# Half-loaded Toeplitz rows for one more pair of heads, and a new order of the adapter splits and of x's first split

## The diff under test

Pair 1 (heads 2 and 3) joins the pairs that load half of their rows. The warm-up matmuls go from 16 and 5 to 9 and 7. VectorE makes the low part of the first reversed x in two halves, the tables of K's second group between them. For the third group of K, ScalarE copies pair 1's Toeplitz table between the first sine and the other two. The two splits of the gate-up adapters (a_hi, a_lo) and the split of the first adapter rows (first_hi) stand elsewhere among the pieces of x and the weights.

```diff
@@ -74,7 +74,7 @@
 HALF = P // 2
 PAIRS = CH // 2
 NTT = 6
-WARM_UP = [16, 5]
+WARM_UP = [9, 7]
 
 AHEAD = 2
 SPLIT_PARTS = [(slice(0, 4), slice(0, C)), (slice(4, 6), slice(0, C)), (slice(6, 7), slice(0, C)),
@@ -90,7 +90,7 @@
 
 
 SHIFT = HALF // 2
-SHIFTED = [2, 3, 6, 7]
+SHIFTED = [1, 2, 3, 6, 7]
 
 TCUT_LAG = 4
 TCUT = TCUT_LAG * P + HALF
@@ -130,7 +130,6 @@
 A_AT = ("gu", 1, 2)
 TURNED_AT = ("gu", 1, 3)
 MASK_AFTER, SPLIT_AFTER = SLOTS + 3, SLOTS + 4
-A_SPLIT_AFTER = [SLOTS, SLOTS + 2]
 
 
 def gathered(i):
@@ -630,7 +629,7 @@
                           (d, q, i) == (C - 1, 1, 1))
 
             for n in range(PAIRS):
-                pe.wait_ge(s_xslo, (1, 3)[n // XP])
+                pe.wait_ge(s_xslo, 2 * (n // XP) + 2)
                 pe.wait_ge(s_ttlo, n + 2 if n else 1)
                 if n >= 6:
                     pe.wait_ge(s_x1, n - 5)
@@ -833,11 +832,13 @@
                 nc.scalar.activation(groups[g]["mag"][:, h - GROUPS[g].start, :], cst[:, CAB:CAB + 2 * NA], ACT.Exp,
                                      scale=s["dre"][:, h:h + 1]).then_inc(s_magA, 1)
 
-            def sines(g):
+            def sine(g):
+                act.wait_ge(s_arg, 2 * g + 1)
+                nc.scalar.activation(groups[g]["sin"], groups[g]["k"][:, :, 0:NA], ACT.Sin, scale=SIN_SCALE).then_inc(s_trig, 1)
+
+            def cosine_and_second_digit(g):
                 t = groups[g]
-                act.wait_ge(s_arg, 2 * g + 1)
                 scale, shift, quarter = (cst[:, x:x + 1] for x in (CSCALE, CSHIFT, CQUARTER))
-                nc.scalar.activation(t["sin"], t["k"][:, :, 0:NA], ACT.Sin, scale=SIN_SCALE).then_inc(s_trig, 1)
                 act.wait_ge(s_arg, 2 * g + 2)
                 nc.scalar.activation(t["trig"][:, :, 0:NA], t["trig"][:, :, 0:NA], ACT.Sin, bias=quarter, scale=-SIN_SCALE).then_inc(s_trig, 1)
                 nc.scalar.activation(t["e2"], t["e2"], ACT.Sin, bias=shift, scale=scale).then_inc(s_trig, 1)
@@ -873,10 +874,12 @@
             nc.scalar.activation(s["trig"][:, 0:CH], s["v"], ACT.Sin, scale=SIN_SCALE)
             nc.scalar.activation(s["trig"][:, CH:2 * CH], s["va"], ACT.Sin, bias=cst[:, CQUARTER:CQUARTER + 1],
                                  scale=-SIN_SCALE).then_inc(s_smallA, 1)
-            sines(0)
+            sine(0)
+            cosine_and_second_digit(0)
             xs_hi(0)
             store_k(0)
-            sines(1)
+            sine(1)
+            cosine_and_second_digit(1)
             for h in range(GROUPS[1].stop, MAGNITUDES_BEFORE):
                 magnitudes(h)
             store_k(1)
@@ -884,8 +887,9 @@
                 tt_hi(0, cols)
             for h in range(MAGNITUDES_BEFORE, CH):
                 magnitudes(h)
-            sines(EARLY)
+            sine(EARLY)
             tt_hi(1)
+            cosine_and_second_digit(EARLY)
 
             def piece_hi(i):
                 slot = i % SLOTS
@@ -947,18 +951,18 @@
             piece_hi(6)
             x_hi(2)
             piece_hi(7)
-            act.wait_ge(s_first, 16 * TB)
-            for tb in range(TB):
-                copy(hi0[tb][:, :], raw0[tb][:, :]).then_inc(s_firsthi, 1)
+            a_hi(0)
             x_hi(3)
             x_hi(4)
             piece_hi(8)
             piece_hi(9)
+            act.wait_ge(s_first, 16 * TB)
+            for tb in range(TB):
+                copy(hi0[tb][:, :], raw0[tb][:, :]).then_inc(s_firsthi, 1)
+            a_hi(1)
 
             for i in range(SLOTS, NP):
                 piece_hi(i)
-                if i in A_SPLIT_AFTER:
-                    a_hi(A_SPLIT_AFTER.index(i))
                 for u in range(UNITS):
                     if ahead_of(unit_end(u), u) == i:
                         gate_silu(u)
@@ -1134,10 +1138,11 @@
             dve.wait_ge(s_skip, 1)
             k_out(0)
             arguments_1(3)
-            xs_lo(0)
+            xs_lo(0, slice(0, 1))
             tables(1)
             arguments_2(1)
             k_out(1)
+            xs_lo(0, slice(1, 2))
             for cols in TPARTS:
                 tt_lo(0, cols)
             arguments_2(3)
@@ -1249,11 +1254,11 @@
             for tb in range(TB):
                 dve.wait_ge(s_firsthi, tb + 1)
                 sub(lo0[tb][:, :], raw0[tb][:, :], hi0[tb][:, :].bitcast(F32)).then_inc(s_firstlo, 1)
+            for tb in range(TB):
+                a_lo(tb)
 
             for i in range(SLOTS, NP):
                 piece_lo(i)
-                if i in A_SPLIT_AFTER:
-                    a_lo(A_SPLIT_AFTER.index(i))
                 for u in range(UNITS):
                     if ahead_of(unit_end(u), u) == i:
                         gated(u)
```

## The program it belongs to

```python
y = irfft(rfft(u * mask, n=2L) * rfft(kernel, n=2L))[..., :L]     # kernel: K[h, l], a sum of 64 exponentials per head
x = x + (y + u * mask * D) * mask                                  # u = x, (32, 64, 1024)
gate = x @ W_gate.T + 0.5 * (x @ A_gate[b].T) @ B_gate[b].T        # b: the adapter of the batch's token
up   = x @ W_up.T   + 0.5 * (x @ A_up[b].T)   @ B_up[b].T
act  = silu(gate) * up
x = x + act @ W_down.T + 0.5 * (act @ A_down[b].T) @ B_down[b].T
```

## Where the time went without the edit

| | |
|---|---|
| time of the profiled execution | 316.27 us |
| its span | 314.3 us (core 6) |
| spans of cores 0, 1, 4, 5 | 291.9, 291.7, 292.4, 290.2 us, mean granted clock 0.98 to 0.99 |
| spans of cores 2, 3, 6, 7 | 312.7, 311.7, 314.3, 313.6 us, mean granted clock 0.88 to 0.89 |
| TensorE busy | 288.1 us (92%) |
| VectorE, ScalarE, GpSimd busy | 171.1, 140.5, 70.7 us |

### Profiler output for the unedited kernel

One profiled execution on the slowest core, in us unless ns is written; L12 is line 12 of the kernel. 1 busy time (PEld: TensorE's weight loads), 2 busy tenths in 40 slices (PEclk: granted clock), 3 DMA queues, 4 the chain that ended last, 5 costly groups with the idle time before them and its releaser, 6 DMA issues.

```text
span 314.3 us, 3534 instructions; the slowest of 8 cores (290.2 to 314.3 us)
## 1 busy us (share of the span) xinstructions
PE 288.1 (92%) x1365; PEld 246.7 (78%) x1365; DVE 171.1 (54%) x284; ACT 140.5 (45%) x208; POOL 70.7 (22%) x76
## 2 busy tenths in 40 slices
PE   0287979869999999999999999999999999999995
PEld 0267969759788888888888888888888888888884
DVE  6876656856845559644764565357436543433021
ACT  6666713644704467534642544456234523322001
POOL 3606444630400538203600630020000000010000
PEclk9998998998888888888888888888889999999999
DMA  6477689426963487845965694574546354542004
GB/s 146 140 124 210 158 219 239 138 80 170 291 208 127 134 234 221 248 160 171 271 193 193 170 291 165 166 226 145 187 151 205 135 193 134 183 140 79 0 2 134
DMA packets 17841, 53.28 MB, mean 170 GB/s; under 512 B 3504, under 2 KB 5696, under 8 KB 17568
## 3 DMA queue, kind: packets, MB, share of 16 engines
q1 hardware_dynamic: 13600, 41.09, 43.1%
q0 software_dynamic: 3648, 11.67, 13.5%
q10 hardware_dynamic: 576, 0.30, 0.3%
HBM read 51.92 MB, written 1.12 MB: 169 GB/s over the span
## 4 chain that ended last, share of the span: by engine, by line
PE 75%; DMA 10%; ACT 4%; SPq 3%; DVE 2%; POOL 1%; issue 1%; DVEq 0%
PE banks L602 72%; DMA ttraw<-k_pad 5%; DMA raw<-wg 2%; DMA k_pad<-ksb 2%; PE banks L726 2%; SPq L491 1%; POOL agraw L527 1%; DMA first_raw<-bg,boff 1%; ACT tt L829 1%; SPq L468 1%; DVE agsplit L1120 1%; PE banks L733 1%; ACT agsplit L829 1%; SPq L487 1%; DVE tt L1120 0%
## 5 line engine op out<-in xcount | busy, mean ns | idle before, releaser
L1120 DVE TENSOR_TENSOR lo<-raw,hi 128x1024 fp32r<-128x1024 f32 (+1 forms) x82 | 94.3, 1159 | 84.8 <-ACT hi L829 83.9
L829 ACT ACTIVATE hi<-raw 128x1024 fp32r<-128x1024 f32 (+1 forms) x82 | 81.6, 1004 | 98.9 <-DMA raw<-wg 44.1
L602 PE MATMUL banks<-hi,xhi 128*128 128x512 f32 (+1 forms) x176 | 76.5, 434 | 3.0 <-ACT xhi L829 3.0
L602 PE MATMUL banks<-lo,xhi 128*128 128x512 f32 (+1 forms) x176 | 75.3, 428 | 0.0
L602 PE MATMUL banks<-hi,xlo 128*128 128x512 f32 (+1 forms) x176 | 53.6, 429 | 0.0
L602 PEld LDWEIGHTS banks<-hi,xhi 128*128 128x128 f32 x176 | 38.5, 219 | 9.6 <-ACT xhi L829 3.1
L602 PEld LDWEIGHTS banks<-hi,xlo 128*128 128x128 f32 x176 | 38.5, 219 | 7.0
L602 PEld LDWEIGHTS banks<-lo,xhi 128*128 128x128 f32 x176 | 38.5, 219 | 6.4
L602 PE MATMUL banks<-xs,tt 128*128 128x256 f32 (+11 forms) x256 | 37.6, 309 | 6.4 <-DVE tt L1120 4.9
L602 PEld LDWEIGHTS banks<-xs,tt 128*128 128x128 f32 x256 | 35.8, 202 | 8.3 <-issue 7.0
L602 PE MATMUL banks<-hi,acthi 128*128 128x512 f32 x88 | 36.7, 417 | 0.0
(11 more groups left out here) (149 smaller groups left out, 292.5 us busy)
## 6 DMA issues: line engine op xcount, KB each, us to landing
raw<-wg SPq DMA_DIRECT2D x40, 512.0 KB, 5.4
raw<-wd SPq DMA_DIRECT2D x22, 512.0 KB, 3.5
ttraw<-k_pad SPq DMA_DIRECT2D x6, 272.0 KB
raw<-wg SPq DMA_DIRECT2D x8, 192.0 KB, 5.7
ttraw<-k_pad SPq DMA_DIRECT2D x8, 140.0 KB, 5.4
xr<-xr SPq DMA_DIRECT2D x1, 1024.0 KB, 6.0
xt<-xt SPq DMA_DIRECT2D x1, 1024.0 KB, 8.8
xr<-xr SPq DMA_DIRECT2D x2, 256.0 KB
```

The lines of the kernel that those rows point to most:

```text
L602: return nc.tensor.matmul(out, w, x, start=start, stop=stop, skip_group_check=True)
L829: return nc.scalar.activation(out, in_, ACT.Copy)
L1120: return V.tensor_tensor(out, a, b, ALU.subtract)
```

## On the chip

Run time went down by 7.9%.

Measured side by side in ten executions each, the kernel before took 316.28 us in the median (315.42 to 317.2) and the changed kernel 311.45 us (290.98 to 315.66); the ratio is 0.9213, 95% interval 0.9186 to 0.9239. That ratio sets only the three executions of the changed kernel without a core at a granted clock of 0.81 (290.98 to 292.22 us) against the ten of the kernel before, all of which lie at 315 us or more, where the profiled one has four such cores.

A forecast was written before the change was run, and what follows sets the result against it. TensorE on its slowest core, busy for 92% of the span, was taken as the bound; 2.1 + 1.0 - 0.2, about 2.9 us, plus 0.6 us for half-clock stretches, gave 313.1 us, range 309.8 to 316.2.

The forecast's parts named there:

- the clock that was taken as given: TensorE on the slowest core: granted clock of 0.81 between 140 and 220 us, contained in the time the gains were taken from.
- The wait for x: First gate-up matmul: its 3.04 us wait for x's high part, until 69.39 us, shrinks; about 2.1 us come off.
- all such stretches: Half-clock stretches that follow TensorE's gaps: shorter gaps may spare some of them, counted as 0.6 us.
- filler: ScalarE before the first adapter rows: an adapter split fills its 3.48 us of idleness, with no gain of its own.
- The tables: Toeplitz tables in the convolution: K's store lands 1 us sooner and the 2.21 us wait at 46.28 us shrinks as much.
- the added copy: ScalarE, in front of pair 1's table: costs 1.11 us, two sines moved behind it pay back 0.9; net loss 0.2 us.
- Pair 4's table: Lands at 43.70 us after 4.41 us of idleness, behind a 4.54 us store of K expected 1 us sooner.
- Pair 1: Its table on ScalarE, at 26.27 us before the change: starts about 0.2 us later because of the added copy.
- 264 KB at 200 GB/s: Pair 1's load shrinks by 264 KB of 544, freeing the queues about 1.2 us sooner.
- The feared loss: Around 18 us TensorE idles, clock falls into pairs 0 and 1, third K group 3 us later: 317.8 us; slower 0.11.

## Afterwards

### Why the prediction was wrong in its time, and what of it held

The prediction said 313.1 us, 3.5 us less than before; measured was 311.45 us in the median, with a ratio of 0.9213 by the executions without a core at a granted clock of 0.81, which is 25 us.

**The step that failed is the clock that was taken as given.** The prediction read a granted clock of 0.81 on the slowest core between 140 and 220 us and added its gains to a time that contained it. That clock was no fixed property of the kernel. The kernel before, run again unchanged, took 295.84 us with no core at 0.81, where it had taken 316.28 us; on three chips only 10 of 82 of its executions had such cores, always in pairs, and at 315 us or more. The profile before had said so itself: cores 0, 1, 4 and 5 ran the same code at a mean clock of 0.98 and ended at 290.2 to 292.4 us, 20 us ahead of cores 2, 3, 6 and 7. So the main cause of the measured 0.9213 is that the kernel before was measured with cores held at 0.81, from about 78 to 240 us in its profiled execution and by their times (315.42 to 317.2 us) in all ten, and that the three executions of the changed kernel that were compared had none. The change's own part, measured where no core of either kernel stands at 0.81, is 0.9857 (0.9817 to 0.9897) and, on another chip, 0.9839 (0.9784 to 0.9894): 4.2 to 4.8 us. The first measurement agrees when held is set against held: seven of the changed kernel's ten executions had held cores, 311.79 us in their median, 4.5 us under 316.28. That is why the plain median of 311.45 us lies near the forecast; it owes that to these seven. That the change makes such pairs rarer is not shown: the changed kernel had them in 2 of 12 later executions, the kernel before in 10 of 82. What sets them off stays open.

The Trainium skill, "TensorE: Matmul & The Clock Gate", section "Seeing it yourself", tells of a peak-current limiter that takes a whole die to 13/16 of the clock once three of its cores run dense matmuls, and holds it while the load lasts. The level agrees with the 0.81 of this trace (13/16 is 0.8125). The rest does not: in this trace one pair of each die fell while the other kept 1.00 (in nine other executions, of these kernels and of parts of the change, both pairs of a die fell), the clock came back at 240 us with TensorE still fully busy, and in 72 of 82 executions with all eight cores at work nothing fell.

**The wait for x was sized from one core, and what follows it was sized too small.** The prediction took 2.1 us off the wait for x's high part; on core 6 it fell from 3.04 to 0.94 us. But over eight cores of the kernel before, run again, the wait had been 0.9 to 3.4 us, 2.2 in the mean, so only 1.3 us came off there. The larger part lay behind it: with the new places of the adapter splits and of the first adapter rows alone, the stretch from the first gate-up matmul to the end took 222.0 us in the mean of the cores instead of 224.6. After waits of 2.3 to 3.4 us the granted clock stood at 0.50, the 1.2 GHz level, for several microseconds of gate-up; the kernel before spent 4.7 us a core at that level behind x, with the new places 0.4, with the whole change 0.85. Half of the difference, an estimate of 2.1 and 1.9 us, is time; the waits for an adapter split that went with it were 0.6 us a core, and the two together come to about the 2.6 us that came off. (Executions differ: two more of the changed kernel spent 0.4 and 1.7 us a core at the half clock there, one more of the kernel before, without held cores, 3.4.) The prediction counted 0.6 us for all such stretches. That its 3.5 us lies near the 4.2 to 4.8 is thus in part luck: too much at the wait made up for too little behind it. How long the wait is does not decide it alone: in the profiled executions here, 29 of 31 waits for x of 2.0 to 3.4 us were followed by the half clock, and 16 of 49 of 0.9 to 1.2 us. The Trainium skill, same page, section "What's actually happening", says that the gate passes half of the pulses until activity opens it. The trace agrees: 0.50 right after the idle stretch, 1.00 some microseconds later.

**The adapter splits were taken for filler and were about half of it.** The prediction had one fill an idle stretch and gave the move no gain. With the first adapter rows alone moved behind x, the kernel gained only 1.2 us (0.9959): TensorE then waited longer for the second adapter split, 1.0 us instead of 0.6 in the mean of the cores and 3.21 us on one; with the splits alone moved, 1.4 us (0.9951); with both, 3.0 us (0.9898).

**The tables are not told apart from their forecast.** The prediction had 1.0 us for them, less 0.2 us for the added copy. The table loads, the warm-up, the sines and the low part of the reversed x in two halves, without the new order around x, measured 0.9979 (0.9951 to 1.0006), 0.6 us, from 0.2 us slower to 1.5 us faster, which holds both 0.8 us and nothing. Pair 4's table, expected 1 us sooner, came on ScalarE at 42.1 us instead of 42.8 in the mean of the cores. Pair 1 was not later, as forecast, but 0.2 us sooner in the mean, though pair 0 started 1.4 us sooner: its table is bound by ScalarE's own list, a load of the sine table and now one copy more, so on one core the wait ahead of pair 1 grew from 1.61 to 2.87 us. (264 KB at 200 GB/s are 1.3 us and not 1.2, which the sum does not use.)

**The feared loss did not come.** The way to a slower kernel was a shorter warm-up that lets the clock fall and delays the third K group by 3 us. In the changed kernel, run again, that group's matmuls began at 30.8 to 32.3 us, before at 31.8 to 32.3; over three profiled executions of each, at 29.8 to 33.2 and 30.0 to 32.5 us.

### What to carry to other kernels

Before a gain is added to a measured time, compare the cores: where cores with the same work differ by 7% in time and by a tenth in granted clock, the slowest core's time is not the kernel's, and a ratio of two such times needs both kernels measured again with the clocks beside them. A wait on TensorE ahead of a dense stretch can cost more than its length: behind most waits of 2 to 3.4 us here several microseconds ran at the half clock, so look at the granted clock behind a wait before pricing it. When a producer's list is reordered, move all that the consumer meets next: taking one item out of the way only brings the consumer sooner to the one behind.

### What the runs showed of the hardware

A pair of neighbouring cores can be held at a granted clock of 0.81, between TensorE's two levels of 1.2 and 2.4 GHz, for about 160 us of dense matmuls: cores 2 and 3 fell at 77 to 78 us, cores 6 and 7 at 79 us, and all four were back at 1.00 by about 240 us. It cost 20.6 us of 225 behind the first gate-up matmul. Between 140 and 220 us the held cores got through 318 or 319 matmuls, the others of the same execution through 374 to 377; that is 0.85 of the work at 0.81 of the clock. In nine executions both pairs of one die were held, six of them at 325 to 329 us, with mean clocks of 0.81 to 0.89 over the whole kernel on those cores. What starts it was not found; one and the same code had it, by their times, in all ten executions of one measurement, in 8 of 23 of another and in none of 18 of a third.
